# Whole tiles over pairs of PSUM banks for every step outside TensorE, and the first two groups placed between the first transposes

## What was changed

Each pair of neighbouring PSUM banks becomes one tile of 128x1024 in fp32; a group still writes one bank, and ScalarE and VectorE read the pair with one instruction once both groups are done. The buffers `xa`, `tmp`, `al`, `tt`, `tg`, `sh` and `u` are cut into slots of 1024 tokens: `tmp` has 2 such slots (it had 3 of 512), `al` 3 (6), `tt` 3 (7), `tg` 1 (2), `xa` 5 (10), `u` 2 whole tiles (3). A pair may be written again when the pair four before it has been read. In the gate stage both halves of `lwi` now come ahead of both halves of `lwg`, and a batch is mostly two tiles. In the first chunk four blocks are transposed, then the first u group runs, then two blocks, the first gate group, and the last two blocks. The loads of the first three weights are released earlier (after token blocks 2, 4 and 7 instead of 4, 6 and 7). The last output tile is still added and stored in halves.

```diff
-N_U, N_XT, N_XTN, N_XA, N_TMP, N_AL, N_TT, N_TG = 3, 3, 2, 10, 3, 6, 7, 2
-BATCHES = ((0, 4), (4, 8), (8, 12), (12, 16), (16, 20), (20, 22), (22, 24))
+N_U, N_XT, N_XTN, N_XA, N_TMP, N_AL, N_TT, N_TG = 2, 3, 2, 5, 2, 3, 3, 1
+BATCHES = ((0, 2), (2, 4), (4, 6), (6, 8), (8, 10), (10, 11), (11, 12))
...
-        def bank_free(c, n):
-
-            n -= 8
+        def banks_free(c, n):
+
+            n -= 4
             if n < 0:
-                c, n = c - 1, n + NG
+                c, n = c - 1, n + NP
...
+            if n < P_K:
+                e.wait_ge(a_gg if n % 2 else a_w3, 12 * c + n // 2 + 1)
+            elif n < P_L:
+                e.wait_ge(a_re, 8 * c + n - P_K + 1)
+            elif n < P_TAIL:
+                e.wait_ge(a_tg if n % 2 else a_ti, 12 * c + (n - P_L) // 2 + 1)
...
-                    e.wait_ge(v_o, 16 * c + 2 * j + h + 1)
+                kind, j = T_P[n]
+                e.wait_ge({"r": a_tr, "v": v_e, "o": v_o}[kind], 8 * c + j + 1)
...
-                mm = e.matmul(psum[n % 8][:, :], w[:, k * 128:(k + 1) * 128],
-                              moving(k), start=(k == 0), stop=(k == nk - 1))
+                mm = e.matmul(psum[n % 4][:, h * HT:(h + 1) * HT],
+                              w[:, k * 128:(k + 1) * 128], moving(k, h),
+                              start=(k == 0), stop=(k == nk - 1))
...
-        e.wait_ge(g_id, 2)
-        for b in range(NB):
+        def transpose_first(b):
+
             e.wait_ge(a_xtn, b + 1)
+            if b >= 2:
+                first_evicted(e, b - 2)
             for j in range(ND):
-                if b >= 4 and j % 4 == 0:
-                    first_evicted(e, b - 4, j // 4)
-                q = j % 4
-                mm = e.matmul(psum[2 * (b % 4) + j // 4][:, q * 128:(q + 1) * 128],
+                mm = e.matmul(psum[2 + b % 2][:, j * BT:(j + 1) * BT],
                               normal(b)[:, j * 128:(j + 1) * 128], ident[:, :],
                               start=True, stop=True)
-                if q == 3:
-                    mm.then_inc(p_t, 1)
+            mm.then_inc(p_t, 1)
+
+        e.wait_ge(g_id, 2)
+        for b in range(4):
+            transpose_first(b)
         for c in range(NCH):
             for j in range(NH):
                 for h in range(2):
                     if j == 0:
-                        if c == 0 and h == 0:
-
-                            first_evicted(e, 5, 0)
-                            first_evicted(e, 5, 1)
                         xn_landed(e, c, h)
-                    group(c, g_u(j, h), "wi", j, h, lambda k: xnv(c, k, h), None)
-                    group(c, g_g(j, h), "wg", j, h, lambda k: xnv(c, k, h), None)
+                    group(c, 2 * j, "wi", j, h,
+                          lambda k, h: xnv(c, k, h * HT, HT), None)
+                    if c == 0 and j == 0 and h == 0:
+                        transpose_first(4)
+                        transpose_first(5)
+                    group(c, 2 * j + 1, "wg", j, h,
+                          lambda k, h: xnv(c, k, h * HT, HT), None)
+                    if c == 0 and j == 0 and h == 0:
+                        transpose_first(6)
+                        transpose_first(7)
+
+                        first_evicted(e, 5)
+                        first_evicted(e, 7)
...
             for j in range(NH):
                 for h in range(2):
-                    q = 2 * j + h
-                    group(c, G_L + 2 * q, "lwi", j, h, lambda k: half(y, k, h),
-                          lambda k: e.wait_ge(v_y, 24 * c + 2 * k + h + 1))
-                    group(c, G_L + 2 * q + 1, "lwg", j, h,
-                          lambda k: half(y, k, h), None)
+                    group(c, P_L + 2 * j, "lwi", j, h, lambda k, h: half(y, k, h),
+                          lambda k: e.wait_ge(v_y, 12 * c + k + 1))
+                for h in range(2):
+                    group(c, P_L + 2 * j + 1, "lwg", j, h,
+                          lambda k, h: half(y, k, h), None)
...
-        def recur(c, q):
-            j, h = q // 2, q % 2
-            i = 24 * c + q
-            b = slot(tmp, q, N_TMP)
+        def recur(c, j):
+            i = 12 * c + j
+            b = slot(tmp, j, N_TMP)
             e.wait_ge(a_be, i + 1)
-            e.scalar_tensor_tensor(b, slot(tt, 40 * c + q, N_TT), 1.0, b,
+            e.scalar_tensor_tensor(b, slot(tt, 20 * c + j, N_TT), 1.0, b,
                                    ALU.add, ALU.mult).then_inc(v_ig, 1)
             e.wait_ge(v_ig, i + 1)
-            e.tensor_mul(b, b, half(y, j, h)).then_inc(v_xb, 1)
+            e.tensor_mul(b, b, tile(y, j)).then_inc(v_xb, 1)
             e.wait_ge(v_xb, i + 1)
-            if h == 0:
-                first = hc[:, j:j + 1]
-                if c > 0:
-                    e.wait_ge(v_hc, 12 * (c - 1) + j + 1)
-            else:
-                o = ((q - 1) % N_TMP) * HT + HT - 1
-                first = tmp[:, o:o + 1]
-                e.wait_ge(v_scan, i)
-            e.tensor_tensor_scan(b, slot(al, q, N_AL), b, first, ALU.mult, ALU.add
-                                 ).then_inc(v_scan, 1)
+            if c > 0:
+                e.wait_ge(v_hc, 12 * (c - 1) + j + 1)
+            e.tensor_tensor_scan(b, slot(al, j, N_AL), b, hc[:, j:j + 1],
+                                 ALU.mult, ALU.add).then_inc(v_scan, 1)
             e.wait_ge(v_scan, i + 1)
-            if h == 1:
-                e.tensor_copy(hc[:, j:j + 1], b[:, HT - 1:HT]).then_inc(v_hc, 1)
...
             a = slot(xa, r, N_XA)
             e.tensor_add(a, a, t).then_inc(v_xe, 1)
 
-        def output(c, j, h):
-            r = 16 * c + 2 * j + h
+        def output(c, j):
+            r = 8 * c + j
+            n = P_T["o", j]
...
             else:
-                e.wait_ge(v_xk, 16 * c + 16)
-            e.activation(slot(sh, i, 2), xnv(c, j, h, 1), AF.Copy,
+                e.wait_ge(v_xk, 8 * c + 8)
+            e.activation(sh[:, :], xnv(c, j, -1, T), AF.Copy,
                          scale=omu[:, j:j + 1]).then_inc(a_sr, 1)
 
-        def restore(c, j):
+        def evict_u(c, j):
+            i = 12 * c + j
+            n = 2 * j
 
             if j >= N_U:
-                e.wait_ge(v_y, 24 * c + 2 * (j - N_U) + 2)
+                e.wait_ge(v_y, i - N_U + 1)
             elif c > 0:
-                e.wait_ge(v_y, 24 * c)
+                e.wait_ge(v_y, 12 * c)
             if c > 0:
                 e.wait_ge(a_hs, 12 * (c - 1) + j + 1)
             e.activation(uv(j, 0, 3), hist[:, 4 * j:4 * j + 3], AF.Copy
                          ).then_inc(a_hr, 1)
-
-        def save(c, j):
-            e.wait_ge(a_u, 24 * c + 2 * j + 2)
-            e.wait_ge(a_hr, 12 * c + j + 1)
+            e.wait_ge(p, NG * c + pair_done(n))
+            e.activation(uv(j, 3, T), psum[n % 4][:, :], AF.Copy).then_inc(a_u, 1)
+            if j >= N_TMP:
+                e.wait_ge(v_y, i - N_TMP + 1)
...
-        def gates(c, q):
-
-            j = q // 2
-            i = 24 * c + q
-            n = G_L + 2 * q
-            tt_free(40 * c + q)
-            e.wait_ge(p, NG * c + n + 1)
-            e.activation(slot(tt, 40 * c + q, N_TT), psum[n % 8][:, :], AF.Tanh,
+                e.wait_ge(v_e, 8 * c + k - 12 + 1)
+
+        def gates(c, j):
+
+            i = 12 * c + j
+            n = P_L + 2 * j
+            tt_free(20 * c + j)
...
                          bias=bi_h[:, j:j + 1], scale=0.5).then_inc(a_ti, 1)
             if i >= N_TG:
                 e.wait_ge(a_al, i - N_TG + 1)
-            e.wait_ge(p, NG * c + n + 2)
-            e.activation(slot(tg, q, N_TG), psum[(n + 1) % 8][:, :], AF.Tanh,
+            e.wait_ge(p, NG * c + pair_done(n + 1))
+            e.activation(slot(tg, i, N_TG), psum[(n + 1) % 4][:, :], AF.Tanh,
                          bias=bg_h[:, j:j + 1], scale=0.5).then_inc(a_tg, 1)
             if i >= N_AL:
                 e.wait_ge(v_scan, i - N_AL + 1)
                 e.wait_ge(a_sq, i - N_AL + 1)
-            if q < N_AL:
...
-
-            i = 24 * c + q
-            b = slot(tmp, q, N_TMP)
+        def root(c, j):
+
+            i = 12 * c + j
+            b = slot(tmp, j, N_TMP)
             e.wait_ge(a_al, i + 1)
-            if q >= N_TMP:
+            if j >= N_TMP:
                 e.wait_ge(v_gh, i - N_TMP + 1)
-                e.wait_ge(v_scan, i - N_TMP + 2)
+                e.wait_ge(v_hc, i - N_TMP + 1)
             else:
-                e.wait_ge(v_y, 24 * c + 24)
-            e.activation(b, slot(al, q, N_AL), AF.Square).then_inc(a_sq, 1)
+                e.wait_ge(v_y, 12 * c + 12)
+            e.activation(b, slot(al, j, N_AL), AF.Square).then_inc(a_sq, 1)
             e.wait_ge(a_sq, i + 1)
...
             for lo, hi in BATCHES:
-                for q in range(lo, hi):
-                    gates(c, q)
-                    if done < 16:
-                        shift_r(c, done)
-                        done += 1
-                for q in range(lo, hi):
-                    root(c, q)
```

(280 more changed lines are left out.)

130 lines of the change are left out of this document (52 added, 78 removed).

## The program it belongs to

```python
xn = _layernorm(x)                      # x: (8, 4096, 1024), one row of 8 per core
# recurrent block, H = 1536
gate, u = xn @ Wg.T, xn @ Wi.T
y   = causal_conv4(u) + conv_b          # per channel
ig  = sigmoid(y @ lru_Wi.T + lru_bi)
rg  = sigmoid(y @ lru_Wg.T + lru_bg)
alpha = exp(-8 * softplus(lam) * rg)
beta  = sqrt(1 - alpha**2 + 1e-6)
h   = scan(h_t = alpha_t * h_(t-1) + beta_t * ig_t * y_t)   # over the 4096 tokens
a   = (gelu(gate) * h) @ Wo.T
# feed-forward block
xr, xk = mix(xn, previous xn; mu_r), mix(xn, previous xn; mu_k)
f   = sigmoid(xr @ W_r.T) * (square(relu(xk @ W_k.T)) @ W_v.T)
out = x + a + f
```

## The kernel as it stood

| what | value |
|---|---|
| median of 3 runs | 1403.94 us |
| profiled execution: its own time / span of its slowest core | 1407.5 / 1406.0 us |
| spans of the 8 cores | 1399.4 to 1406.0 us |
| mean granted TensorE clock of the cores | 0.991 to 0.996 |
| busy: TensorE / ScalarE / VectorE | 1348.7 / 824.3 / 809.8 us |
| instructions: TensorE / ScalarE / VectorE | 6208 / 1320 / 1188 |
| ScalarE in the gate stage, mean of one 128x512 instruction: tanh, tanh, exp, square, sqrt, token shift | 675, 677, 813, 620, 722, 706 ns |
| one table load of ScalarE | 1283 ns |
| VectorE in the gate stage, mean of one 128x512: gate, times y, scan, times gelu, token shift | 685, 692, 1284, 693, 750 ns |

### One profiled run, no edit

One profiled execution on the slowest core, in us unless ns is written; L12 is line 12 of the kernel. 1 busy time (PEld: TensorE's weight loads), 2 busy tenths in 40 slices (PEclk: granted clock), 3 DMA queues, 4 the chain that ended last, 5 costly groups with the idle time before them and its releaser, 6 DMA issues.

```text
span 1406.0 us, 21416 instructions; the slowest of 8 cores (1399.4 to 1406.0 us)
## 1 busy us (share of the span) xinstructions
PE 1348.7 (96%) x6208; PEld 609.3 (43%) x6208; DVE 809.8 (58%) x1188; ACT 824.3 (59%) x1320; POOL 171.2 (12%) x326
## 2 busy tenths in 40 slices
PE   3999989999999999999999999998999999999998
PEld 2444434434444444444444444443444444444444
DVE  5873177773387336865348715778446840667733
ACT  6766578761176768783037687787204766787610
POOL 1111010011111101101111110101111111101110
PEclk9999999999999999999999999999999999999999
DMA  8889995768522662347852274225875222223573
GB/s 224 173 165 153 190 227 130 159 89 166 179 97 76 143 199 72 75 68 95 192 171 76 75 188 154 68 57 87 131 173 180 75 84 88 87 69 50 73 144 121
DMA packets 92034, 176.58 MB, mean 126 GB/s; under 512 B 34064, under 2 KB 34064, under 8 KB 91920
## 3 DMA queue, kind: packets, MB, share of 16 engines
q0 software_dynamic: 35328, 100.68, 36.3%
q1 hardware_dynamic: 56592, 74.52, 18.6%
HBM read 181.46 MB, written 34.60 MB: 154 GB/s over the span
## 4 chain that ended last, share of the span: by engine, by line
PE 75%; ACT 9%; DVE 8%; issue 6%; DMA 2%; ACTq 0%; DVEq 0%; SPq 0%
PE pb L323 75%; DVE tmp L453 3%; DMA xn<-xtn 2%; ACT tt L656 2%; DVE tmp L440 2%; DVE tmp L443 2%; ACT L656 1%; ACT tg L661 1%; ACT tmp L683 1%; DVE bst L385 1%; ACT sh L585 1%; ACT xtn L555 1%; ACT tmp L685 1%; ACT L693 0%; DMA xt_sb<-xt 0%
## 5 line engine op out<-in xcount | busy, mean ns | idle before, releaser
L323 PE MATMUL pb<-y,ring 128*128 128x512 bf16 x2304 | 504.2, 382 | 16.0 <-ACT tt L656 16.0
L323 PEld LDWEIGHTS pb<-y,ring 128*128 128x128 bf16 x2304 | 226.1, 98 | 293.5 <-issue 26.4
L323 PE MATMUL pb<-xn,ring 128*128 128x512 bf16 x1536 | 332.7, 379 | 0.0
L323 PE MATMUL pb<-xs,ring 128*128 128x512 bf16 x1024 | 231.7, 381 | 0.9 <-ACT tt L656 0.9
L323 PEld LDWEIGHTS pb<-xn,ring 128*128 128x128 bf16 x1536 | 150.5, 98 | 181.3 <-issue 0.6
L427 DVE SCALAR_TENSOR_TENSOR tmp<-u,cv,tmp 128x512 f32<-128x512 bf16 x192 | 144.0, 750 | 71.1 <-ACT tmp L615 61.0
L323 PE MATMUL pb<-gg,ring 128*128 128x512 bf16 x768 | 169.0, 379 | 0.0
L609 ACT ACTIVATE u<-pb 128x512 bf16<-128x512 f32 x96 | 57.2, 595 | 184.5 <-PE pb L323 184.5
L323 PEld LDWEIGHTS pb<-xs,ring 128*128 128x128 bf16 x1024 | 100.8, 98 | 123.9 <-issue 5.3
L323 PE MATMUL pb<-ka,ring 128*128 128x512 bf16 x512 | 124.5, 390 | 15.4 <-ACT tt L656 8.9
L416 DVE SCALAR_TENSOR_TENSOR xs<-xn,cv,sh 128x512 bf16<-128x512 bf16 x64 | 47.8, 750 | 145.2 <-ACT sh L585 145.2
(11 more groups left out here) (66 smaller groups left out, 1097.1 us busy)
## 6 DMA issues: line engine op xcount, KB each, us to landing
xa<-x SPq DMA_DIRECT2D x64, 256.0 KB, 7.0
out<-xa SPq DMA_DIRECT2D x64, 256.0 KB, 3.9
xt_sb<-xt SPq DMA_DIRECT2D x27, 512.0 KB, 7.0
ring<-lwi_s POOLq DMA_DIRECT2D x36, 384.0 KB, 3.4
ring<-lwg_s POOLq DMA_DIRECT2D x36, 384.0 KB, 3.4
ring<-wo POOLq DMA_DIRECT2D x32, 384.0 KB, 6.0
ring<-wi_s POOLq DMA_DIRECT2D x36, 256.0 KB, 2.9
ring<-wg_s POOLq DMA_DIRECT2D x36, 256.0 KB, 2.9
```

The lines of the kernel that those rows point to most:

```text
L323: mm = e.matmul(psum[n % 8][:, :], w[:, k * 128:(k + 1) * 128], moving(k), start=(k == 0), stop=(k == nk - 1))
```

## Timing with the edit

The kernel now needs 2.7% less time.

The changed kernel takes 1368.62 us against 1405.66 us before (medians of 4 runs each; ratio 0.9734, 95% interval 0.9697 to 0.977). One of the four runs of each kernel fell into the chip's slower state (1568.12 us before, 1500.94 us after); the ratio leaves these two out. The profiled execution took 1366.8 us, with cores of 1360.2 to 1365.2 us. Before, the cores took 1399.4 to 1406.0 us; the median over the cores falls from 1400.2 to 1361.6 us.

What follows compares the result with a forecast made beforehand. The prediction took TensorE to bound the kernel nearly everywhere. It summed 1404 - 28 (gate-stage waits) - 2 (start) = 1374 us, and 1373 us with fewer TensorE restarts; range 1363 to 1393 us.

Steps and rivals of the forecast that it cites:

- a first stretch that it called undisturbed: First stage: 210 TensorE matmuls take 45.98 us, 0.219 us each, so 96 matmuls of a batch need 21.0 us.
- The waits: Gate projections and the step into the tail: about 28 of 32.3 us of TensorE's waits for ScalarE come back.
- The two causes it named: Gate-stage loop shortens because squares wait only for the batch before, and 1024-wide instructions save about 0.3 us per pair.
- Fewer restarts of TensorE: TensorE restarting less often takes the forecast from 1374 to 1373 us.
- The start: First chunk: two groups of about 2.2 us fill holes between transposes; some 2 us are saved.
- The way to the other side: Pairs released whole pass ScalarE's waits on one group (2.6 us) sooner; loop over 21 us gives near 1435 us; slower 0.05.
- The main term: Gate projections and the step into the tail: about 28 us of TensorE's waits for ScalarE saved.
- the two small ones: 2 us saved at the start of the first chunk, and fewer TensorE restarts, taking 1374 to 1373 us.

## Review

### Why the prediction was right

**The main cause.** The kernel gained 37 us (1405.66 to 1368.62) because ScalarE no longer waits for VectorE's scans of its own batch in the stage of the gate projections. With three half-tile slots in `tmp`, the third and fourth square of a batch had to wait until VectorE had scanned the first and second half of that same batch, 85.0 us in all. This made one round of ScalarE and VectorE 22.96 us long, where TensorE needs 20.72 us for the batch's 96 matmuls. (The forecast took 21.0 us for TensorE, from a first stretch that it called undisturbed and whose first matmuls ran slower.) With two whole-tile slots and two tiles to a batch, the square waits only for the batch before, the round is TensorE's 20.72 us, and ScalarE waits for TensorE. Two runs show it from both sides. The kernel before, with all its half-width instructions and only a fourth half slot in `tmp` (paid for with one slot each of two other buffers), took 1364.84 us, as fast as the full change, with no wait of TensorE left in the stage. The changed kernel, with all its whole-tile instructions but a wait for the scan of its own batch put back, took 1402.43 us against 1406.12 before.

**The waits: right.** The forecast took 28 of 32.3 us of TensorE's waits for ScalarE in and behind the gate stage; 28.3 us came back (one wait of 4.0 us is left, in the first chunk, where ScalarE stands in order behind a normalization that waited 11.10 us for a DMA transfer). Over the eight cores these waits fell from a mean of 29.9 us to 0.9 us.

**The two causes it named: one was not needed.** The forecast let the slots and the cheaper instructions share the gain. The cheaper instructions are real. In the gate stage a tile's six ScalarE instructions take 1116 + 1113 + 1244 + 1136 + 1046 + 1152 = 6807 ns where twelve half-width ones took 2 x 4213 = 8426 ns, so a batch with its two table loads takes 16.2 us (estimated beforehand: 15.8) instead of 19.4. But 19.4 us was already below 20.72, and below the forecast's own 21.0: ScalarE's work alone was not too long, work and wait together were. The cheaper instructions were not needed, since half-width ones with a fourth slot did as well. They were not enough either in the kernel with the wait put back, where 16 us of work and 6.4 us of waiting made 22.36 us, nearly the old round; but that wait is a whole tile's. Against the old wait of 4.02 us they would just have sufficed by an estimate, 20.72 - 4.63 + 4.02 = 20.1 us; no run has whole-tile instructions with so short a wait, so this is not shown.

The Trainium skill, "Perfetto Trace Analysis", section "Optimization Strategy", says that the same gap repeating on the engine that should be saturated can mean that there is not enough room for the next tile, by the number of buffers or the size of tiles. The traces here agree: in the first chunk TensorE waited 1.35 to 2.09 us between batches, and one more slot of 512 columns removed these waits. The slot that was short was not TensorE's own, but one that VectorE frees for ScalarE. The Trainium skill, "VectorE: DVE Perf Modes", section "The TRN2 errata — SBUF-src ops pay a fixed extra latency per instruction", says that VectorE and ScalarE instructions that read SBUF pay a fixed cost each, which a large tile pays once. The traces agree: a pair of VectorE's 692 ns multiplications became one of 1225 ns, 159 ns less, and a pair of ScalarE's 620 ns squares one of 1046 ns, 194 ns less.

**Fewer restarts of TensorE: right in kind, far too small.** The forecast gave 1 us for it. In one stretch of four stages the kernel before lost 10.66 us against the changed one, 6.81 us in waits and the other 3.85 us nearly all in slower matmuls behind them. Over the eight cores of the two traces the mean span fell by 38.7 us (1400.9 to 1362.2), 29.0 us of it waits for ScalarE; the start gave nothing, so some 9.7 us are left for matmuls that ran slower behind a wait and for the restarts themselves.

**The start: wrong.** The forecast expected 2 us from running two groups between the transposes. The stage behind the first one, k, began at 112.95 us against 112.72 us, and over the eight cores at a median of 113.90 against 113.89 us. The first u group could start only at 22.83 us, after TensorE had waited 3.55 us for ScalarE's copy of the fourth transposed block. It took 3.57 us for its 8 matmuls, 0.45 us each where the later ones take 0.216 (the forecast: 2.2 us for a group), and TensorE, in order, made the fifth and sixth transposes that were ready or nearly so wait behind it; the last normalization moved from 27.05 to 29.92 us. With all transposes first the changed kernel took 1367.53 us in one run, no different in total.

**The way to the other side** was that a pair of banks, freed only as a whole, hands each wait of ScalarE to TensorE sooner. It did not come: with 4.63 us of room in a batch there is no wait to hand on. (Its 1435 us does not follow from 1404 us and 48 waits of 1 us, which make 1452; it fits if the 17 waits of before are counted off, which the forecast does not say.)

The sum was 1404 - 28 - 2 - 1 = 1373 us; the missing 2 us at the start and the larger saving on restarts leave it at the measured 1368.62 us, near the forecast and inside its range. The main term was right for its reason; that the two small ones missed in opposite directions is luck.

### What to carry to other kernels

When an in-order engine works in batches and another engine frees its slots, count the slots against the batch: with fewer slots than a batch needs, the batch waits for its own results, and two engines that are each under 60% busy still hold up a third. Look for such a wait (ScalarE's square on VectorE's scan) before making instructions wider; here one half slot, 2 KB per partition, was worth all of the 37 us. What counts is work and wait together against the bounding engine's round. Wider instructions cut the work (19.4 to 16.2 us here), but where the batch still waits for itself they lengthen the wait, since a whole tile has to pass through the other engine (6.41 us in place of 4.02 us).

### What the runs showed of the hardware

TensorE's matmuls can run slower for a while after a wait. In the kernel before, each stretch's granted clock (the columns are the stretch, TensorE's busy us, its granted clock, DMA share, GB/s):

```profile
489.50:593.20 103.70, 103.70 (x481) 1.00 0.43 117
593.20:595.80 2.60, 0.06 (x1) 1.00 0.84 117
595.80:618.30 22.50, 22.48 (x97) 0.92 0.32 46
```

After 103.7 us of uninterrupted work and 2.6 us of idleness the clock was granted at 0.92 over the next 22.5 us, that is, part of them at the lower of its two levels, 1.2 GHz, and 96 matmuls took 22.57 us instead of 20.88. Not each wait did this: of three waits of about 2.1 us in the first chunk two were followed by 96 matmuls in 20.88 us and one by 96 in 22.57 us.

Where nothing interrupts it TensorE takes 331.52 us for 1536 matmuls, 215.8 ns each. The Trainium skill, "TensorE: Matmul & The Clock Gate", section "Wait — 56ns, not 53.3ns?", gives 215.7 ns for back-to-back matmuls of 512 columns at the full clock. The trace agrees. From the second chunk on the changed kernel's trace shows no wait of TensorE between matmuls, so what is left to gain there is not in its waits.

The first u group's 0.45 us per matmul came while the records grant the full clock (1.00). Its weight loads start 0.43 us apart, twice the later 0.216 us. With all transposes first in the changed kernel the same spacing shows over about nine matmuls, and in the kernel before over about two. The cause was not tried.
